# Turning gathered rows for the experts by transposing DMA transfers

## The edit

The rows of a block are turned by `dma_start_transpose` from SBUF to SBUF, issued by SyncE: two transfers for each tile of 128 tokens (one of 128 x 256 and one of 128 x 128 float16), eight a block. SyncE waits for the gather of the block and for the products that last read the `chunks` buffer. TensorE waits for the transfers before the block's first product, and the next gather into the same `rows` buffer waits for them too. The PSUM bank of the turn, TensorE's transposes and ScalarE's copies are gone from this stage (the shared expert does not change).

```diff
+    TURNS = (((0, 2), (2, 1)), ((0, 1), (1, 2)))
+    TURNED = 16 * 2 * TILES
...
-        ff = FeedForward(nc, m, nf, y_done)
+        ff = FeedForward(nc, m, nf, y_done, turns=False)
+        chunks = m.sb("chunks", [P, 2, 3, BLOCK], F16)
...
+            def turn(t):
+
+                if t.live(n):
+                    a = t.slot(2)
+                    sp.wait_ge(got[a], t.use(2, 16 * TILES, 16 * TILES))
+                    need(sp, ff.pair_mm, t.times(nf, -nf))
+                    for s in range(TILES):
+                        words = rows[:, a, s, 0:ROWS // 2].bitcast(F16)
+                        for first, count in TURNS[s * 2 // TILES]:
+                            start = chunk_columns(s, first).start
+                            sp.dma_start_transpose(out=chunks[:, a, first:first + count, s * P:(s + 1) * P],
+                                                   in_=words[:, start:start + count * P]).then_inc(chunks_in[a], 16)
+
+            def step(i):
+                load(i.back(-LEAD - 1))
+                turn(i)
+
+            run_steps(n, LEAD + 1, 0, step)
...
-                    need(pool, ff.turned, t.times(2, -2))
+                    need(pool, chunks_in[a], t.use(2, TURNED))
...
-                    if j:
-                        ff.keep_chunks(act, i, n, j - 1)
...
-                    pe.wait_ge(ff.chunks_done, b.times(2, 2))
+                    pe.wait_ge(chunks_in[b.slot(2)], b.use(2, TURNED, TURNED))
...
-                        ff.gate_up(pe, u, [(w[:, 0], w[:, 1], f) for f in (2 * j, 2 * j + 1)], [ff.chunks[:, b.slot(2)]] * 2)
+                        ff.gate_up(pe, u, [(w[:, 0], w[:, 1], f) for f in (2 * j, 2 * j + 1)], [chunks[:, b.slot(2)]] * 2)
...
-                    if j:
-                        if j == 1 and i.live(n):
-                            pe.wait_ge(got[i.slot(2)], i.use(2, 16 * TILES, 16 * TILES))
-                        ff.turn(pe, i, n, j - 1, lambda t, s: rows[:, t.slot(2), s, 0:ROWS // 2].bitcast(F16), k["eye16"])
```

More of the change, by code:

```diff
@@ L1512, in experts @@
         nat_in = m.sems("nat_in", 2)
-        got, added = m.sems("got", 2), m.sems("added", 2)
+        got, added, chunks_in = m.sems("got", 2), m.sems("added", 2), m.sems("chunks_in", 2)
         block = m.block()
@@ L1560, in load @@
                     sp.dma_start(nat_d[:, ring], wd_dram[e].rearrange("(f p) d -> p f d", p=P)).then_inc(nat_in[ring], 16)
-            run_steps(n, LEAD + 1, 0, lambda i: load(i.back(-LEAD - 1)))
+            def turn(t):
[13 more added lines that the diff above has]
+            run_steps(n, LEAD + 1, 0, step)
         @block.gpsimd
```

## What the kernel has to compute

```python
capacity = math.ceil(n / E * TOP_K)                 # 16384 / 16 * 2 = 2048
topk_score, topk_ids = jax.lax.top_k(scores.T, capacity)
xg = x[topk_ids]                                    # [16, 2048, 192]
gate = jax.nn.silu(jnp.einsum('ecd,efd->ecf', xg, Wg))
up = jnp.einsum('ecd,efd->ecf', xg, Wu)
out = jnp.einsum('ecf,edf->ecd', gate * up, Wd)     # F_EXP = 768
out = out * topk_score[..., None]
y = jnp.zeros((n, d), x.dtype).at[topk_ids.reshape(-1)].add(out.reshape(-1, d))
```

## Baseline

| | before |
|---|---|
| time, median of 3 | 2710.37 us |
| profiled execution: its time / its span | 2705.08 us / 2703.4 us |
| TensorE busy | 2454.0 us (91%) |
| VectorE busy | 1964.5 us (73%) |
| ScalarE busy | 1519.3 us (56%) |
| GpSimd busy | 1422.1 us (53%) |
| mean granted clock of TensorE | 0.967 |
| DMA traffic | 295.62 MB, mean 109 GB/s |

### Its profile

One profiled execution on the slowest core, in us unless ns is written; L12 is line 12 of the kernel. 1 busy time (PEld: TensorE's weight loads), 2 busy tenths in 40 slices (PEclk: granted clock), 3 DMA queues, 4 the chain that ended last, 5 costly groups with the idle time before them and its releaser, 6 DMA issues. The chain is left out here.

```text
span 2703.4 us, 70466 instructions
## 1 busy us (share of the span) xinstructions
PE 2454.0 (91%) x28184; PEld 2013.1 (74%) x28184; DVE 1964.5 (73%) x4255; ACT 1519.3 (56%) x1979; POOL 1422.1 (53%) x1604
## 2 busy tenths in 40 slices
PE   4999599999999868999947999999999999999997
PEld 4777266666666557888836888888888888888886
DVE  7998799999999745777745666566666666666653
ACT  5877599999999913333323444444444444444443
POOL 6886157777777750111103555555555555555553
PEclk9999599999999979999968999999999999999998
DMA  5776567766776345233223343324343433343322
GB/s 156 222 216 197 123 148 163 162 168 163 162 168 162 110 153 157 81 86 86 80 82 88 76 83 76 81 46 82 77 81 77 82 77 64 63 79 80 46 49 24
DMA packets 244199, 295.62 MB, mean 109 GB/s; under 512 B 44320, under 2 KB 216736, under 8 KB 243872
## 3 DMA queue, kind: packets, MB, share of 16 engines
q1 hardware_dynamic: 188576, 221.86, 30.7%
q0 software_dynamic: 55296, 69.25, 15.1%
HBM read 185.61 MB, written 105.38 MB: 108 GB/s over the span
## 5 line engine op out<-in xcount | busy, mean ns | idle before, releaser
L958 PE MATMUL experts_gu_ps<-experts_chunks,experts_wgu 128*128 128x256 f16 x6144 | 704.8, 273 | 2.5 <-DVE experts_h L1010 1.5
L958 PEld LDWEIGHTS experts_gu_ps<-experts_chunks,experts_wgu 128*128 128x128 f16 x6144 | 600.0, 98 | 73.0 <-DVE experts_h L1010 1.8
L1593 POOL DMA_INDIRECT out<-experts_y,experts_ids x256 | 417.1, 1629 | 446.3 <-DVE experts_y L1693 387.8
L996 ACT ACTIVATE experts_silu<-experts_gu_ps 128x512 f32<-128x512 f32 x384 | 208.6, 595 | 628.9 <-PE experts_gu_ps L963 628.9
L1010 DVE SCALAR_TENSOR_TENSOR experts_h<-experts_gu_ps,experts_silu 128x512 f32<-128x512 f32 x384 | 251.1, 686 | 390.0 <-PE experts_gu_ps L963 304.3
L979 PE MATMUL experts_y_ps<-experts_wd,experts_h_hi 128*128 128x192 f16 x3072 | 396.3, 246 | 0.8 <-DVE experts_h_lo L1017 0.8
L800 DVE TENSOR_SCALAR att_dist<-att_d_ps 128x512 f32<-128x512 f32 x576 | 377.1, 680 | 22.8 <-PE att_d_ps L695 11.7
L979 PE MATMUL experts_y_ps<-experts_wd,experts_h_lo 128*128 128x192 f16 x1536 | 377.9, 246 | 0.0
L1580 POOL DMA_INDIRECT experts_rows<-packs,experts_ids x256 | 273.4, 1068 | 149.9 <-issue 59.4
L1017 DVE TENSOR_TENSOR experts_h_lo<-experts_h,experts_h_hi 128x512 f16<-128x512 f32 x384 | 265.6, 692 | 69.9 <-ACT experts_h_hi L1003 39.9
L979 PEld LDWEIGHTS experts_y_ps<-experts_wd,experts_h_hi 128*128 128x128 f16 x3072 | 270.5, 98 | 13.3 <-issue 10.6
(11 more groups left out here) (215 smaller groups left out, 4721.7 us busy)
## 6 DMA issues: line engine op xcount, KB each, us to landing
att_moving<-stack SPq DMA_DIRECT2D x128, 192.0 KB
att_fixed<-stack SPq DMA_DIRECT2D x256, 96.0 KB
packs<-att_xpack SPq DMA_DIRECT2D x64, 224.0 KB, 3.0
gates_pack<-packs SPq DMA_DIRECT2D x32, 448.0 KB, 4.7
values<-emb_vals SPq DMA_DIRECT2D x64, 204.0 KB
att_vals<-values SPq DMA_DIRECT2D x64, 204.0 KB
h<-emb_h SPq DMA_DIRECT2D x64, 192.0 KB
stack<-emb_q_parts SPq DMA_DIRECT2D x64, 192.0 KB
```

The source lines that it names most:

```text
L958: pe.matmul(self.gu_ps[v][:, half, j, :], w[v][j][:, s, cols], chunks[v][:, x, tokens], start=j == 0 and c == 0, stop=False, skip_group_ch ...
L996: self.nc.scalar.activation(self.silu[:, u % 2], self.gu_ps[u % 2][:, :, 0, :], ACT.Silu, scale=1.0 / SPLIT).then_inc(self.silu_done, 1)
L1593: nc.gpsimd.indirect_dma_start(out=out_dram, in_=y[:, a, s, :], in_offset=None, compute_op=ALU.add, out_offset=bass.IndirectOffsetOnAxis(a ...
```

## A guess before measuring

TensorE, never idle in the steady part, was taken to set the experts' stage's pace. Removing its transposes was worth 65 us, counted as 62 to allow for the first blocks; copies and DMA added nothing: 2648 us, range 2636 to 2760.

## Measured

The edit saved 1.3% of the run time.

The kernel with the change takes 2675.14 us (median of four runs, 2673.02 to 2678.54) beside 2710.72 us for the kernel before (four runs). The ratio is 0.9873 with a 95% interval of 0.9853 to 0.9893: 35.6 us faster. The profiled execution took 2674.5 us, with a span of 2672.8 us.

The account below looks back on a forecast made before the run.

Parts of the forecast that it names:

- The price of a transpose: Experts' stage, TensorE: twelve transposes a block over 64 blocks at 84 ns each, 65 us, almost all setting the end.
- The first block: Start of the experts' stage, where TensorE waits for other things: 3 us of the 65 us left ungained.
- ScalarE's copies are worth nothing: Experts' stage: ScalarE loses two copies a block, for a gain of nothing, because it has slack.
- the transfers fit in a block's time: Experts' stage, DMA: eight transfers a block take 7.1 or 11 us, within about 18.4 us, engines filled to about 95%.
- the case that the forecast feared: Pieces holding an engine 0.16 us or more make 22.8 us a block; TensorE waits, about 2930 us; chance of slower 0.32.
- the busy share of the other engines: Steady part of the experts' stage: VectorE, ScalarE and GpSimd busy for 47 to 64% of each 250 us stretch.

## Looking back

### Why the kernel got faster, but by less than forecast

**The measured outcome.** The kernel took 2675.1 us in place of 2710.7, because twelve transposes left each block (512 tokens, four blocks to an expert) of a stage where TensorE, past the start, has no idle time to speak of: four blocks take 75.14 us in place of 77.81, from one start of ScalarE's SiLU to the same one four blocks later. Over 16 experts that is 42.7 us. Some 8 us of it are given back once, at the start of the stage, where the first block's transfers have no other block to hide behind.

**The direction was right, and the time lay in the stated range of 2636 to 2760 us; the gain was put at 62 us and was 35.6.** Two terms of that sum were mis-sized, and both made the forecast too fast.

- *The price of a transpose.* The forecast divided the busy time of the transposes by their count, 38.9 us by 462 = 84 ns, and took 65 us off the stage. That busy time holds the end of the last transpose of each row of six, 0.17 us, which the next matmuls overlap. What a transpose takes from TensorE is the distance to the next start, 56 ns. With every transpose doubled in the kernel before, the kernel grew by 45.1 us and four blocks by 2.69 us (56 ns for each added transpose), while the busy time of one fell to 70 ns. This term was 22 us too large, and is most of the miss. The page VectorE: DVE Perf Modes of the Trainium skill, in its section The three transpose paths, gives TensorE 390 ns for 128 x 128 in bf16. Here, in float16, one transpose has a record of 219 ns (median) and takes 56 ns from a TensorE that has other matmuls before and behind it, and the measurement decides.
- *The first block.* The forecast left 3 us for the first blocks, worked out from no row. From the first gather to the first product it took 18.19 us where it had been 10.20. With this one block turned by TensorE again, it took 10.24 us, and the kernel 2668.3 us. This term was 5 us too small.

**That ScalarE's copies are worth nothing** held: doubling TensorE's transposes alone in the kernel before, with the same copies, costs as much for one transpose (2.69 us for 48) as taking out transposes and copies together gives back (2.67 us for 48). Nothing is left for the copies.

**That the transfers fit in a block's time** held, but not by the reasoning. The forecast priced a packet like those of the gathers, at 0.115 us, and came to 11 us a block and DMA engines filled to 95%. Its count of 1536 packets a block was not far off (1792 came: over the whole execution queue 1 counts 303264 packets where it counted 188576), but the price was over five times too high: a packet of the transposing transfers held an engine for about 20 ns. They took 2.3 us of the 16 engines a block, and the share went to 0.54. Most of the length of a block's turn is SyncE's, which takes about 1.25 us for each transfer, one after another: for the first block, eight took 11.5 us from the first issue to the product that waits for them. That this is near the forecast 11 us is chance. In the steady part it is hidden with room to spare, as SyncE's own waits in the changed kernel show (waiting line, releaser, us in total, times, longest us; L963 is the last of the gate and up products):

```profile
SPq L82 <- PE experts_gu_ps L963: 448.6, 62, 9.0
```

In 62 of 64 blocks SyncE waits for the buffer of turned rows (`chunks`) to come free, 7.2 us on average, before it may issue, and TensorE waits for the transfers once, at the start. With the turns of all blocks but the first two left out of the changed kernel, it took 2674.4 us and four blocks the same 75.14 us: neither the transfers nor their traffic slow TensorE by anything that these times show. So the case that the forecast feared, transfers longer than a block, did not occur. The page DMA: Bandwidth & Descriptors of the Trainium skill says in its rules for kernel authors to issue a DMA early and to wait late, so that its fixed cost overlaps with compute; blocks 1 to 63 agree, with no wait, and block 0 shows the 8 us where there is nothing to overlap.

The forecast read the busy share of the other engines as 47 to 64% of a stretch; VectorE's 163.10 us of 250 in the second stretch are 65%, which changes nothing.

### What to carry to other kernels

Where an engine's instructions overlap, price one that is to be taken out by what it adds to the distance between starts of its neighbours, or by comparing steps of the same loop with and without it; the busy time divided by the count is too high for short rows of instructions. Work that moved to DMA was free here only in the steady part of the pipeline: look at the first block by itself, where its whole latency stands in the open, and keep the short way there if the engine is idle anyway. For a row of DMA transfers compare two lengths with the block's time, that of the engines and that of the queue that issues them one by one.

### What the runs showed of the hardware

- SyncE spends about the same on a transposing transfer of 128 x 256 as on one of 128 x 128 float16: for the first seven of the first block, in the order of the program, 1.29, 1.22, 1.25, 1.23, 1.23, 1.25 and 1.23 us, where the first, third and sixth have twice the columns. The median of all 512 is 1.24 us (1.12 to 2.51). At these two sizes the length of the turn goes by the number of transfers and not by their bytes.
- Transposing transfers beside gathers, adding stores and weight loads raised the DMA share by 0.12 to 0.16 over the kernel that turns only its first two blocks, in 250 us stretches from 1500 to 2650 us, and changed the matmuls' pace by nothing that the trace shows (75.14 us for four blocks with and without them). The packets of the gathers and adding stores held the engines slightly longer beside them: from 1500 to 2300 us queue 0 took 32.1% for 32912 packets, where it took 30.5% for 32992.
